# A MetaFormer block on Trainium2: k's chain one slot behind the transposes, first slots ordered one by one, weights loaded and split differently

## The chip, the cores and the metric

The kernel runs on the 8 NeuronCores of one Trainium2 chip. Each core works alone on 4 of the 32 images; there is no traffic between cores. The metric is device time in microseconds (us), that of the slowest core.

## What is computed

```python
def reference(x, w_qkv, w_out, b_out, ln_scale, router_w, router_b, expert_w, expert_b):   # x: (32, 64, 64, 128) f32
    n1 = layernorm(x)                                   # over the 128 channels
    q, k, v = split(n1 @ w_qkv, 3)                      # 4 heads of 32, n = 4096 positions of an image
    q = softmax(q, over the 32 of a head) / sqrt(32)
    k = softmax(k, over the 4096 positions); v = v / n
    out = (q @ (k^T v)) @ w_out + b_out                 # linear attention: k^T v is 32x32 a head
    x = x + layernorm(out) * ln_scale
    t = layernorm(x)
    p = softmax(t @ router_w + router_b)                # 8 experts
    top_p, top_i = top_k(p, 2); top_p = top_p / sum(top_p)
    return x + sum over the two chosen of top_p * (t @ expert_w[e] + expert_b[e])
```

## The kernel before

A core's 4 images are cut into M = 32 tiles of 512 positions (128 partitions x T = 4 groups), G = 8 tiles to an image. All 8 experts are computed for each position and weighed with gates, two of which are not zero. f32 operands are split into two f16 parts (`x1h` and `x1l`, `wq_h` and `wq_l`), and a product is made of three f16 matmuls.

The work is a software pipeline in **slots**. In slot n each engine goes through a written list of steps (`ORDER`), and a step named s works on tile n - LAG[s]. Every engine executes its own list strictly in order; semaphores hold a step until what it reads is there. `PHASES` says from which slot which list holds. Besides, `PREPARE` says in which slot each part of the weights' preparation is done (step `prepare`).

The steps that the text speaks of, with their LAG before:

- `st1` (0, VectorE): moments of the tile of x. `rlog`, `rexp`, `nmean` (ScalarE, each slot): 1/std as exp(-0.5 ln var), and -mean; the trace shows them as `lnv`, `rs`, `nmean`.
- `xn1` (1, GpSimd): normalise. `x1t` (1, TensorE): transpose into bank `t0`. `hi1` (1, ScalarE) and `lo1` (1, VectorE): the f16 parts `x1h` and `x1l`.
- `kt` (1, TensorE): k into bank `pk`. `kmax`, `bound` (1, VectorE): running maximum. `kexp` (2, ScalarE): `ket`. `ket` (2, TensorE): turned back, `ke` (2, ScalarE): copied, `ctx` (2, TensorE) and `csum` (2, VectorE): k^T n1 added up; at the last tile of an image `rk` to `mix` make the matrix that q is multiplied by.
- `q`, `qmax`, `qsub` (8), `qexp`, `qsum`, `qr` (9), `qn`, `qt`, `qtc` (10): q and its softmax. `o`, `st3` (10), `x2`, `st2` (11): attention output, residual. `xn2` to `e2` (12): second normalisation, router, top 2. `e2p` to `gate` (13). `experts`, `weigh`, `prod` (14): the 24 expert matmuls of a tile (L442 to L444), its gate products on ScalarE and VectorE. `pairs`, `ysum`, `y` (15, GpSimd), `store` (16).

So a tile's experts start in slot m + 14: 14 slots fill the pipeline (0 to 13), 18 more slots take in a new tile, and after slot 31 the front steps fall away one after the other.

Banks of PSUM: `t0`, `t1`, `pk`, two of `pq`, three of `px`. The experts turn in the three of `px`; before they start these are lent to others.

The order around the change: SyncE's queue issues the loads of tiles 0 to 3, then the expert and router weights (`we`, `wr`, and their last rows `we_last`, `wr_last` repeated over the partitions), then `wo`, `bo`, `ln_s`, then the other tiles. ScalarE's queue issues `w_qkv` in three column blocks. All of them share the core's 16 DMA engines. GpSimd subtracts the last row from the expert weights (L632, "fold") in slot 4.

```python
LAG = dict(
    st1=0, xn1=1, x1t=1, hi1=1, lo1=1, q=8, kt=1, qmax=8, qsub=8, qexp=9, qsum=9, qr=9, qn=10, qt=10, qtc=10,
```

Of the kernel before, what the change touches and what calls it, by code (L numbers as in the profile page):

```python
# [36 lines left out]
EARLY_O, EARLY_K, EARLY_C = 4, 10, 7  # L37


WARM_UP = 16  # L40
# [7 lines left out]
    sum3=15, pairs=15, ysum=15, y=15, store=16, finish=14,
)

PREPARE = dict(fold=4, cast=5, largest=6, top=7, scale=8, raw=9, high=10, mix=9, low=11, use=11)
# [6 lines left out]
        pe=("mixp qt o x1t experts.0.0 ket kt experts.0.1 experts.1.0 q ctx experts.1.1 prepare experts.2.0 experts.2.1 "  # L58
            "experts.3.0 experts.3.1 x2t cturn rout cv"),
        act=("cnt e2p hi2 kexp hi1 qtc e2 prod.0 rlog prod3 nmean prod.1 cn rexp prod.2 prepare ke shrink prod.3 qexp"),  # L60
        pool=("ysum xn2 gate gc gb xn1 qn y prepare sum3 gap pairs"),
        dve=("qsub x2.0 st1.0 x2.1 weigh.0.0 topi st3.0 weigh.0.1 weigh.0.2 mix st2.0 st1.1 lo1 oh weigh.0.3 weigh.1.0 "
            "prepare weigh.1.1 kmax weigh.1.2 x2.2 qmax weigh.1.3 r2 top bound weigh.2.0 st2.1 weigh.2.1 qsum finish.0 "
            "weigh.2.2 csum rk weigh.2.3 x2.3 st3.1 cm lo2 qr weigh.3.0 weigh.3.1 weigh.3.2 finish.1 weigh.3.3"),
# [943 lines left out]
```

## Time and profile before

| what | value |
|---|---|
| median of 3 runs | 435.96 us (435.29 to 436.15) |
| the profiled execution's own time | 433.67 us |
| span of its slowest core (core 1), and of the fastest (core 5) | 431.9 us, 428.3 us |
| busy over the span: TensorE, VectorE, ScalarE, GpSimd | 91%, 93%, 77%, 83% |
| the chain that ended last, shares | TensorE 62%, VectorE 22%, issue 8%, GpSimd 3% |
| mean granted TensorE clock, core 1 and core 5 | 0.982, 0.988 |

The span runs from the first to the last instruction of a core; the profiled execution's time is 1.8 us longer than it. Times in the rows below are counted from the start of the span. A line number (L442) is that of the kernel printed above. PE is TensorE (PEld its weight loads), DVE VectorE, ACT ScalarE, POOL GpSimd, SP SyncE; SPq and ACTq are instructions of the queue, which issue transfers or wait.

### The profile page before, as it was taken

The numbers are of one execution on the slowest core, as the hardware profiler recorded it, in microseconds if no ns is written. First come the engines' busy times: TensorE is split into PE (matmuls) and PEld (weight loads), VectorE is DVE, ScalarE is ACT, GpSimd is POOL, SyncE is SP. The second block draws the span as 40 slices with busy tenths as digits, with TensorE's granted clock in tenths as the row PEclk, the third lists the DMA queues.
The fourth block names the chain that finished last, engine by engine and source line by source line (L and its number), as shares of the span: only waits on it lengthen the run. The fifth ranks groups of instructions, "written<-read, shape, count | busy, mean of one in ns | idle before, by whom it ended". The sixth has DMA issues, their size and how long they took to land.

```text
span 431.9 us, 10963 instructions; the slowest of 8 cores (428.3 to 431.9 us)
## 1 busy us (share of the span) xinstructions
PE 394.7 (91%) x2714; PEld 258.4 (60%) x2714; DVE 400.3 (93%) x1530; ACT 334.1 (77%) x1064; POOL 356.4 (83%) x553
## 2 busy tenths in 40 slices
PE   6667688889999999999999999999999999999883
PEld 6445567666666666666667666666665555545421
DVE  2587869999999999999999999999999999999987
ACT  2446656569998899999988999999987666787873
POOL 6354626549999899999998999999889888788983
PEclk9689989999999999999999999999999999999999
DMA  7712101000111111111111011100000000010011
GB/s 188 117 40 61 50 24 49 27 2 2 51 50 52 49 50 52 49 50 52 49 50 38 14 52 50 52 24 27 25 27 27 26 26 27 28 46 28 27 49 49
DMA packets 12657, 18.92 MB, mean 44 GB/s; under 512 B 1459, under 2 KB 4531, under 8 KB 12596
## 3 DMA queue, kind: packets, MB, share of 16 engines
q1 hardware_dynamic: 12160, 18.04, 14.1%
q8 instruction: 23, 0.38, 0.3%
q14 instruction: 38, 0.31, 0.2%
q10 hardware_dynamic: 436, 0.20, 0.2%
HBM read 9.84 MB, written 8.39 MB: 42 GB/s over the span
## 4 chain that ended last, share of the span: by engine, by line
PE 62%; DVE 22%; issue 8%; POOL 3%; ACT 2%; DMA 1%; DVEq 0%; ACTq 0%; POOLq 0%
PE t L321 9%; PE px L442 9%; PE px L444 9%; PE px L443 9%; PE pq L404 9%; DVE acc L963 7%; PE t L367 5%; DVE st L811 3%; DVE x L837 2%; PE pk L353 1%; DMA wq<-in_L_conv_w_qkv 1%; PE pk L355 1%; PE pk L354 1%; DVE qsum L863 1%; DVE t L937 1%
## 5 line engine op out<-in xcount | busy, mean ns | idle before, releaser
L563 ACT ACTIVATE prod<-px,gate 128x128 f32<-128x128 f32 x512 | 148.5, 395 | 12.4 <-PE px L444 12.0
L963 DVE SCALAR_TENSOR_TENSOR acc<-px,gate,acc 128x128 f32<-128x128 f32 x324 | 109.7, 339 | 1.3
L442 PE MATMUL px<-we_h,x2h 128*128 128x512 f16 x256 | 96.9, 378 | 5.4 <-DVE acc L963 4.0
L444 PE MATMUL px<-we_h,x2l 128*128 128x512 f16 x256 | 96.9, 379 | 0.0
L443 PE MATMUL px<-we_l,x2h 128*128 128x512 f16 x256 | 96.9, 379 | 0.0
L702 POOL TENSOR_TENSOR prod<-prod 128x1280 f32<-128x1280 f32 (+1 forms) x31 | 84.0, 2711 | 3.7 <-ACT prod L563 3.5
L650 POOL TENSOR_SCALAR xn<-xa,nmean,rs 128x128 f32<-128x128 f32 x128 | 55.7, 450 | 25.8 <-ACT rs L523 25.7
L667 POOL TENSOR_SCALAR xn<-x,nmean,rs 128x128 f32<-128x128 f32 x128 | 55.4, 447 | 0.1
L404 PE MATMUL pq<-mix,qt 128*128 128x256 f32 x224 | 54.8, 387 | 0.5 <-DVE qe L855 0.2
L442 PEld LDWEIGHTS px<-we_h,x2h 128*128 128x128 f16 x256 | 24.8, 97 | 39.8 <-issue 31.2
L404 PEld LDWEIGHTS pq<-mix,qt 128*128 128x128 f32 x224 | 40.5, 189 | 9.5 <-issue 3.7
L710 POOL TENSOR_TENSOR prod<-prod 128x640 f32<-128x640 f32 (+1 forms) x31 | 44.9, 1449 | 0.7
L321 PE MATMUL t<-ident,xn 128*128 128x128 f32 x256 | 40.5, 282 | 4.3 <-POOL xn L650 3.2
L444 PEld LDWEIGHTS px<-we_h,x2l 128*128 128x128 f16 x256 | 24.9, 97 | 30.3
L657 POOL TENSOR_TENSOR qn<-qe,qr 128x512 f32<-128x512 f32 x32 | 33.5, 1047 | 10.2 <-DVE qr L869 10.2
L726 POOL TENSOR_TENSOR acc<-acc,prod 128x512 f32<-128x512 f32 x31 | 39.3, 1267 | 2.8 <-DVE acc L963 0.2
L963 DVE SCALAR_TENSOR_TENSOR acc<-px,gate,x 128x128 f32<-128x128 f32 x108 | 37.0, 343 | 3.1 <-PE px L444 2.1
L367 PE MATMUL t<-xn,ke 128*128 128x129 f32 x256 | 37.2, 290 | 0.2
L482 ACT ACTIVATE ket<-pk,bound,sigma 128x512 f32<-128x512 f32 x32 | 26.9, 841 | 13.3 <-DVE bound L886 11.7
L321 PEld LDWEIGHTS t<-ident,xn 128*128 128x128 f32 x256 | 29.8, 145 | 11.2 <-POOL xn L650 5.3
L367 PEld LDWEIGHTS t<-xn,ke 128*128 128x128 f32 x256 | 33.3, 199 | 3.5 <-ACT ke L494 1.9
L837 DVE SCALAR_TENSOR_TENSOR x<-pq,rs,xa 128x128 f32<-128x128 f32 x112 | 33.7, 338 | 0.0
(143 smaller groups left out, 944.5 us busy)
## 6 DMA issues: line engine op xcount, KB each, us to landing
xa<-in_x SPq DMA_DIRECT2D x32, 256.0 KB, 2.7
out<-acc SPq DMA_DIRECT2D x31, 256.0 KB, 2.0
prod<-in_L_ffn_expert_w SPq DMA_DIRECT2D x2, 512.0 KB, 9.0
out<-acc SPq DMA_DIRECT2D x2, 128.0 KB, 1.7
wq<-in_L_conv_w_qkv ACTq DMA_DIRECT2D x3, 64.0 KB, 4.1
wo<-in_L_conv_w_out SPq DMA_DIRECT2D x1, 64.0 KB, 8.5
bo<-in_L_conv_b_out SPq DMA_DIRECT2D x1, 64.0 KB, 8.6
ln_s<-in_L_conv_ln_scale SPq DMA_DIRECT2D x1, 64.0 KB, 9.6
```

Of the source, the lines that this page charges most:

```text
L321: last = nc.tensor.transpose(dst[:, tile_of(t)], src(t), ident[:, :])
L367: last = mm(ctx_ps(m), ke[:, m % 2, tile_of(t)], xn1[:, m % XN, t, :], start=(t == 0), stop=(t == T - 1))
L404: last = mm(attention_banks(m)[:, t * 2 * P:(t + 1) * 2 * P], qt[:, m % 2, tile_of(t)], mix[:, b % 2, :], start=True, stop=True)
L442: mm(bank, hi, we_h[:, w], start=True, stop=False)
L443: mm(bank, hi, we_l[:, w], start=False, stop=False)
L444: mm(bank, lo, we_h[:, w], start=False, stop=True).then_inc(S["exps" if half else "expv"], 1)
L563: last = af(prod[:, m % 2, e, tile_of(t)], unit_bank(m, 2 * t + 1)[:, e * P:(e + 1) * P], ACT.Copy, scale=gate[:, m % 2, t, HALF + e:HALF ...
L650: last = gp.tensor_scalar(xn1[:, m % XN, t, 0:P], xa[:, m % XA, tile_of(t)], nmean[:, n % 2, LN1 + t:LN1 + t + 1], rs[:, n % 2, LN1 + t:LN ...
L667: last = gp.tensor_scalar(xn2[:, m % 2, tile_of(t)], x2[:, m % X2, tile_of(t)], nmean[:, n % 2, LN2 + t:LN2 + t + 1], rs[:, n % 2, LN2 + t ...
L702: gp.tensor_tensor(prod[:, r, 0:2, groups], prod[:, r, 0:2, groups], prod[:, r, 2:4, groups], ALU.add).then_inc(S["pairs"], 1)
L710: gp.tensor_tensor(prod[:, r, 0, groups], prod[:, r, 0, groups], prod[:, r, 1, groups], ALU.add).then_inc(S["ysum"], 1)
L963: v.scalar_tensor_tensor(out=a, in0=unit_bank(m, 2 * t)[:, e * P:(e + 1) * P], scalar=gate[:, m % 2, t, e:e + 1], in1=x2[:, m % X2, tile_o ...
```

## The change

It has these parts:

1. `kt`, `kmax` and `bound` get LAG 2 in place of 1, and everything behind them but q's steps moves by one: `kexp` to `cm` 3, `o` 11, `x2` 12, `xn2` 13, `gate` 14, `experts` 15, `y` 16, `store` 17. `st1` to `lo1` and `q` to `qtc` stay. There is one slot more.
2. The first tiles' k alternates between `pk` and a half of `pq` (`k_bank`, tiles 1, 3 and 5 in `pq`).
3. ScalarE takes the moments only for the columns that are in use (`moments`): one logarithm instead of two before slot 11. In slots 0 to 2 `nmean`, `rlog` and `rexp` stand ahead of `hi1`.
4. `w_qkv` comes in one transfer; `wo`, `bo`, `ln_s` follow it on ScalarE's queue. SyncE's queue waits for `w_qkv` to land before it issues tile 1. `wq_h` and `wq_l` are made of the 256 columns of q and k alone.
5. The centring of `wo` and `bo` moves from slot 4 into slot 0, behind a wait for their three transfers. The fold is cut into quarters, done by GpSimd in slots 2, 3, 3 and 4. Its two memsets of `x2h` and `x2l` move from ahead of slot 0 to slots 5 to 8.
6. Slots 8 to 14 have a list each. The lists for the main part are unchanged; those of the last slots only lose steps that have no tile there any more. TensorE's 16 warming matmuls become 8.

```diff
-EARLY_O, EARLY_K, EARLY_C = 4, 10, 7
+EARLY_O, EARLY_K, EARLY_C, EARLY_P = 4, 10, 7, 7
-WARM_UP = 16
+WARM_UP = 8
...
-PREPARE = dict(fold=4, cast=5, largest=6, top=7, scale=8, raw=9, high=10, mix=9, low=11, use=11)
+PREPARE = dict(rows=(5, 6, 7, 8), wo=1, fold=(2, 3, 3, 4), cast=5, largest=6, top=7, scale=8, raw=9, high=10, mix=9, low=11, use=12)
...
     "fill": dict(
...
+        pe=("kt ket prepare x1t cv mixp ctx cturn"),
+        act=("kexp prepare shrink rlog ke nmean hi1 cn rexp cnt"),
+        pool=("xn1 prepare"),
+        dve=("st1.0 rk st1.1 mix kmax prepare cm bound lo1 csum"),
...
-PHASES = [(0, 'boot'), (3, 'fill'), (9, 'ramp'), (13, 'main'), (33, 'drain'), (41, 'tail')]
+PHASES = [(0, 'boot'), (3, 'fill'), (8, 'r8'), (9, 'r9'), (10, 'r10'), (11, 'r11'), (12, 'r12'), (13, 'r13'), (14, 'r14'), (15, 'main'), (34, 'drain'), (42, 'tail')]
...
+        def k_bank(m):
+            return "pq" if m < EARLY_P and m % 2 else "pk"
+
+        def k_ps(m):
+            return pq[:, 0:512] if k_bank(m) == "pq" else pk[:, :]
...
+        def moments(n):
+
+            return slice(0 if n < M else T, 3 * T if n >= LAG["st3"] else T)
...
             load(0)
+            sp.wait_ge(S["wq_in"], 16)
             load(1)
...
-                at_least(pe, S["kmax"], m)
-                at_least(pe, S["kexp"], m)
+                take(k_bank(m), (S["kmax"], m + 1), (S["kexp"], m + 1))
...
-            for col, of in ((0, 0), (P, 2 * P), (2 * P, P)):
-                act.dma_start(wq[:, col:col + P], w_qkv[:, of:of + P]).then_inc(S["wq_in"], 16)
+            act.dma_start(wq[:, :], w_qkv).then_inc(S["wq_in"], 16)
+            act.dma_start(wo[:, 0:P], w_out).then_inc(S["wo_in"], 16)
+            act.dma_start(bo[:, 0:P], b_out.partition_broadcast(P)).then_inc(S["wo_in"], 16)
+            act.dma_start(ln_s[:, :], ln_scale.partition_broadcast(P)).then_inc(S["wo_in"], 16)
...
-                    pool.wait_ge(S["w_in"], 16 * 7)
-                    gp.tensor_tensor(we, we, we_last, ALU.subtract).then_inc(S["folded"], 1)
+                for q, at in zip(quarters, PREPARE["fold"]):
+                    if n == at:
+                        pool.wait_ge(S["w_in"], 16 * 4)
+                        gp.tensor_tensor(we[:, q], we[:, q], we_last[:, q], ALU.subtract).then_inc(S["folded"], 1)
```

**GpSimd, from the mask to the fold.** Before, with what each instruction waits for (`s_rows` is the memsets, `s_w_in` the transfers of the weights); a group of four L650 is the `xn1` of one tile, tiles 0 to 3 here.

```order
L620 AFFINE_SELECT head_mask<-head_mask 128x128 [waits s_maskd]
L623 MEMSET x2h 32x2048 [waits s_const]
L625 MEMSET x2l 32x2048 [waits s_rows]
L650 TENSOR_SCALAR xn<-xa,nmean,rs 128x128 [waits s_nmean,s_rs,s_rows]
L650 TENSOR_SCALAR xn<-xa,nmean,rs 128x128 x3
...
L650 TENSOR_SCALAR xn<-xa,nmean,rs 128x128 [waits s_nmean,s_rs]
L650 TENSOR_SCALAR xn<-xa,nmean,rs 128x128 x3
L632 TENSOR_TENSOR prod<-prod 128x1024 [waits s_w_in]
L633 TENSOR_TENSOR wr<-wr,wr_last 128x8
```

The same place in the changed kernel, where L699 is `xn1` and L676 the fold (`prod` is the storage that `we` and `we_last` are kept in):

```order
L662 AFFINE_SELECT head_mask<-head_mask 128x128 [waits s_maskd]
L699 TENSOR_SCALAR xn<-xa,nmean,rs 128x128 [waits s_nmean,s_rs,s_const]
L699 TENSOR_SCALAR xn<-xa,nmean,rs 128x128 x3
L699 TENSOR_SCALAR xn<-xa,nmean,rs 128x128 [waits s_nmean,s_rs]
L699 TENSOR_SCALAR xn<-xa,nmean,rs 128x128 x3
L676 TENSOR_TENSOR prod<-prod 128x256 [waits s_w_in]
L699 TENSOR_SCALAR xn<-xa,nmean,rs 128x128 [waits s_nmean,s_rs]
L699 TENSOR_SCALAR xn<-xa,nmean,rs 128x128 x3
L676 TENSOR_TENSOR prod<-prod 128x256 [waits s_w_in] x2
```

The memsets are gone from here, and the first wait for the weights stands behind the `xn1` of tile 1 instead of tile 3: the `xn1` of tile 2 is now queued behind it.

**ScalarE, one slot of the filling.** Before:

```order
L482 ACTIVATE ket<-pk,bound,sigma 128x512
L473 CAST x1h<-t0 128x512
L516 ACTIVATE lnv<-st,eps 128x4
L517 ACTIVATE lnv<-st,eps 128x8
L530 ACTIVATE nmean<-st 128x12
L523 ACTIVATE rs<-lnv,ln_xs 128x12
L494 COPY ke<-px 128x512
L489 ACTIVATE shrink<-bound 128x1
```

The changed kernel:

```order
L521 ACTIVATE ket<-pk,bound,sigma 128x512
L528 ACTIVATE shrink<-bound 128x1
L556 ACTIVATE lnv<-st,eps 128x4
L533 COPY ke<-px 128x512
L572 ACTIVATE nmean<-st 128x4
L512 CAST x1h<-t0 128x512
L565 ACTIVATE rs<-lnv,ln_xs 128x4
```

`x1h` (step `hi1`) stood right behind `ket` (step `kexp`), ahead of the moments; it now stands behind most of them, and only `rs` follows it.

**TensorE, one slot of the filling.** Before: the transposes into `t0` (step `x1t`), those of `ket`, k, and `ctx`.

```order
L321 MATMUL t0<-ident,xn1 128x128 x4
L321 MATMUL px<-ident,ket 128x128 x4
L353 MATMUL pk<-x1h,wq_h 128x512
L354 MATMUL pk<-x1h,wq_l 128x512
L355 MATMUL pk<-x1l,wq_h 128x512
```

The changed kernel:

```order
L390 MATMUL pq<-x1h,wq_h 128x512
L391 MATMUL pq<-x1h,wq_l 128x512
L392 MATMUL pq<-x1l,wq_h 128x512
L359 MATMUL px<-ident,ket 128x128 x4
L359 MATMUL t0<-ident,xn1 128x128 x4
```

k's three matmuls stood behind the transposes of their own tile; they now open the slot, with the `x1h` and `x1l` that the slot before has made.

## Rows read from the trace of the kernel before

**Rows 1.** Windows of core 1: busy us (instructions) by engine, clock, DMA share, GB/s

```profile
41.50:88.90 47.40, 37.55 (x288) 29.59 (x288) 41.18 (x130) 27.56 (x69) 27.04 (x50) 0.96 0.12 35
88.90:307.10 218.20, 218.16 (x1583) 148.09 (x1584) 215.84 (x855) 195.38 (x625) 207.59 (x319) 1.00 0.12 41
```

**Rows 2.** Line L442 on core 1: duration min/median/max, first and last start us

```profile
L442 PE MATMUL px<-we_h,x2h x256: 376/379/379, 88.9 to 424.5; 128*128 128x512 f16 x128
```

**Rows 3.** Line L442 on core 5

```profile
L442 PE MATMUL px<-we_h,x2h x256: 376/379/379, 85.1 to 420.9; 128*128 128x512 f16 x128
```

**Rows 4.** Timeline of core 1, slots 6 and 7: start, duration, idle before

```profile
35.39 0.66 PE L321 MATMUL t<-ident,xn 128*128 128x128 f32 x4
35.44 0.78 ACT L482 ACTIVATE ket<-pk,bound,sigma 128x512 f32<-128x512 f32 x1 [1.26 <-DVE bound L886]
35.61 0.76 DVE L811 BATCH_NORM_STATS2 st<-xa 128x6 f32<-128x256 f32 x2
36.11 0.58 ACT L473 CAST x1h<-t 128x512 f16<-128x512 f32 x1
...
36.72 0.69 DVE L844 TENSOR_TENSOR x1l<-t,x1h 128x512 f16<-128x512 f32 x1 [0.35 <-ACT x1h L473]
...
37.11 0.30 ACT L523 ACTIVATE rs<-lnv,ln_xs 128x12 f32<-128x12 f32 x1
...
37.52 1.73 POOL L650 TENSOR_SCALAR xn<-xa,nmean,rs 128x128 f32<-128x128 f32 x4 [2.17 <-ACT rs L523]
...
38.53 0.68 DVE L874 TENSOR_REDUCE kmax<-pk 128x1 f32<-128x512 f32 x1
39.24 0.22 DVE L886 SCALAR_TENSOR_TENSOR bound<-kmax,sigma,bound 128x1 f32<-128x1 f32 x1
...
39.38 0.34 DVE L897 SCALAR_TENSOR_TENSOR csum<-csum,shrink,t 128x129 f32<-128x129 f32 x1
39.50 0.78 ACT L482 ACTIVATE ket<-pk,bound,sigma 128x512 f32<-128x512 f32 x1 [1.42 <-DVE bound L886]
```

**Rows 5.** Timeline of core 1 where the fold runs

```profile
24.06 2.48 DVE L886 SCALAR_TENSOR_TENSOR bound<-kmax,sigma,bound 128x1 f32<-128x1 f32 x1
24.18 2.34 POOL L632 TENSOR_TENSOR prod<-prod 128x1024 f32<-128x1024 f32 x1
```

**Rows 6.** DMA issues of core 1: engine, count, KB, us from issue to landing

```profile
wq<-in_L_conv_w_qkv ACTq DMA_DIRECT2D x3, 64.0 KB, 4.1
...
wr_last<-in_L_ffn_router_w SPq DMA_DIRECT2D x1, 4.0 KB, 12.1
```

**Rows 7.** Timeline of core 1, two issues of SyncE's queue: start, duration

```profile
0.80 1.80 SPq L269 DMA_DIRECT2D xa<-in_x  x4
...
4.68 3.94 SPq L279 DMA_DIRECT2D wr_last<-in_L_ffn_router_w  x1
```

**Rows 8.** Window of core 1 while the weights land

```profile
8.00:16.00 8.00, 3.68 (x19) 2.46 (x19) 4.45 (x14) 2.97 (x8) 2.25 (x6) 0.87 0.93 111
```

**Rows 9.** VectorE's groups of core 1: busy us, mean ns, idle before

```profile
L849 DVE TENSOR_REDUCE qmax<-pq 128x16 f32<-128x512 f32 x32 | 21.7, 677 | 0.0
L863 DVE TENSOR_REDUCE qsum<-qe 128x16 f32<-128x512 f32 x32 | 21.4, 668 | 0.0
L855 DVE TENSOR_TENSOR qe<-pq,qmax 128x512 f32<-128x512 f32 x32 | 21.3, 665 | 0.0
...
L869 DVE RECIPROCAL qr<-qsum 128x16 f32<-128x16 f32 x32 | 7.5, 235 | 0.0
```

**Rows 10.** Windows of core 1, one tile's experts each: tiles 17, 25, 26, 27

```profile
284.80:296.20 11.40, 11.40 (x85) 7.71 (x83) 11.40 (x46) 10.35 (x35) 11.27 (x18) 1.00 0.07 25
...
369.10:379.30 10.20, 9.67 (x65) 5.37 (x65) 10.15 (x45) 7.41 (x26) 8.46 (x13) 1.00 0.07 26
379.30:388.50 9.20, 8.74 (x54) 4.86 (x54) 9.18 (x45) 7.39 (x26) 8.61 (x13) 1.00 0.06 21
388.50:397.00 8.50, 8.50 (x52) 4.76 (x52) 8.43 (x42) 6.28 (x23) 7.68 (x11) 1.00 0.03 11
```

More of the change, by code:

```diff
@@ L57 @@
     "boot": dict(
[L58 to L64, printed above, removed]
+        pe=("prepare x1t kt"),
@@ new lines @@
+        act=("kexp prepare shrink rlog ke nmean hi1 cn rexp cnt"),
+        pool=("xn1 prepare"),
+        dve=("st1.0 rk st1.1 mix kmax prepare cm bound lo1 csum"),
+    ),
+    "r8": dict(
+        pe=("prepare kt mixp ket q x1t cv ctx cturn"),
+        act=("shrink kexp rlog cn cnt nmean rexp prepare ke hi1"),
+        pool=("prepare xn1"),
+        dve=("st1.0 cm st1.1 kmax mix prepare bound qmax lo1 qsub rk csum"),
+    ),
+    "r9": dict(
+        pe=("ket prepare kt cturn mixp x1t ctx q cv"),
+        act=("kexp ke cnt qexp shrink rlog nmean rexp prepare cn hi1"),
+        pool=("xn1 prepare"),
+        dve=("st1.0 st1.1 kmax qsum bound lo1 mix rk qmax cm csum qsub prepare qr"),
+    ),
@@ new lines @@
+    "r10": dict(
+        pe=("x1t mixp ket kt ctx q cturn prepare qt cv"),
+        act=("shrink prepare kexp hi1 ke qexp nmean rlog rexp cn cnt qtc"),
+        pool=("prepare xn1 qn"),
+        dve=("st1.0 prepare lo1 st1.1 kmax qsum csum qr rk bound mix qmax cm qsub"),
+    ),
+    "r11": dict(
+        pe=("cv x1t q ket mixp kt o cturn prepare ctx qt"),
+        act=("kexp hi1 qexp prepare ke cn rlog rexp qtc nmean cnt shrink"),
+        pool=("xn1 qn prepare"),
+        dve=("prepare st1.0 st1.1 lo1 cm qmax mix qsum qsub qr kmax st3.0 rk st3.1 bound csum"),
+    ),
@@ new lines @@
+    "r12": dict(
+        pe=("q qt prepare cturn o x1t mixp ket kt cv ctx"),
+        act=("shrink qexp kexp qtc hi1 nmean ke rlog cnt prepare cn rexp"),
+        pool=("qn xn1 prepare"),
+        dve=("mix rk st1.0 x2.0 x2.1 x2.2 x2.3 qmax st2.0 st2.1 qsum cm st1.1 st3.0 st3.1 qr lo1 kmax prepare qsub bound "
+            "csum"),
+    ),
+    "r13": dict(
+        pe=("qt x1t q kt x2t o prepare rout ket cv ctx mixp cturn"),
+        act=("cnt cn qexp prepare kexp qtc hi1 shrink hi2 ke rlog nmean rexp e2"),
+        pool=("qn xn1 prepare xn2 gap"),
+        dve=("x2.0 x2.1 x2.2 qsum x2.3 qr st1.0 qmax lo1 mix rk kmax lo2 st1.1 prepare st2.0 st2.1 top st3.0 st3.1 qsub "
+            "bound topi csum oh cm"),
+    ),
@@ L83 @@
+    "r14": dict(
+        pe=("mixp q kt qt x1t o x2t ket rout cturn ctx cv prepare"),
+        act=("kexp prepare cnt qexp hi1 qtc e2p shrink hi2 ke rlog rexp cn nmean e2"),
+        pool=("qn xn1 prepare xn2 gb gc gate gap"),
+        dve=("x2.0 qmax rk x2.1 x2.2 x2.3 qsum st1.0 st2.0 st2.1 kmax st3.0 bound lo1 lo2 st1.1 mix st3.1 r2 qr top qsub "
+            "cm topi prepare csum oh"),
     ),
@@ L105 @@
[L105 to L109 removed]
+        pe=("experts.0.0 experts.0.1 experts.1.0 prepare x2t experts.1.1 experts.2.0 o rout experts.2.1 experts.3.0 "
+            "experts.3.1"),
```

136 lines of the change are left out of this document (63 added, 73 removed).

## The prediction

> **What bounds the kernel now.** I read it in three stretches. First the line of the expert matmuls: on core 1, the slowest, the first one starts at 88.9 us [rows 2], so 88.9 us pass before the stage that costs most begins. Then the windows: from 88.9 to 307.1 TensorE is busy for 218.16 of 218.20 us and VectorE for 215.84 [rows 1]; one tile takes 11.4 us there with both of them full [rows 10]. The reader should see that nothing is to be had in that stretch unless work leaves it. Late in the kernel, where no tile comes in any more, VectorE is the bound: 10.15 of 10.20 us for tile 25 [rows 10]. Before 88.9 the view to read is the timeline. In a slot of the filling [rows 4] no engine is full; what sets the pace is a ring: `ket` on ScalarE at 35.44, behind it `x1h` at 36.11, `x1l` on VectorE at 36.72, k on TensorE, `kmax` at 38.53, `bound` at 39.24, and the next `ket` at 39.50. One turn is 4.06 us, and each member waits for the one before: ScalarE idles 1.42 us until `bound`. GpSimd's `xn` hangs on this ring through `rs`, and idles 2.17 us before it. From slot 8 on (41.5 us) q, the attention and the router come in, and VectorE is busy for 41.18 of 47.40 us [rows 1]: that part is nearly VectorE's already, with 6.2 us of idle time.
>
> So the kernel is: 88.9 us of start, a full middle, a VectorE end. The change touches the start and, by one slot's shift, the end.
>
> **The ring is cut.** With k's matmuls opening the slot on the parts made in the slot before, `kmax`, `bound` and `ket` no longer stand between one tile's `x1h` and the next. What is left is the ring of the normalisation: `rs` (0.30) to `xn` (1.73) to the transposes (0.66) to `x1h` (0.58) and back to `rs`, since ScalarE now has `rs` right behind `x1h` [rows 4]. That is 3.27 us, and with the handovers that the same rows show (0.11 from the end of `rs` to `xn`, some 0.05 each at the others, less the overlap of 0.1 between two ScalarE instructions) 3.4 us. The other engines fit under it: VectorE has 0.76 + 0.68 + 0.22 + 0.69 + 0.34 = 2.7 us in such a slot. A slot of the filling thus costs 3.4 instead of 4.06 or more, 0.66 less; over slots 3 to 7 that is 3.3 us.
>
> **The fold's block goes.** On core 1 the 0.22 us `bound` took 2.48 us because GpSimd ran the fold of 2.34 us from 24.18 on [rows 4, 5]; the ring stood for 2.3 us. Cut in quarters, one piece can hold VectorE for about 2.34 / 4 = 0.6 us. Core 5, where the first expert matmul starts at 85.1 [rows 3], is 3.8 us ahead of core 1; I take 2.3 of these to be this block. It is a gain on the slowest core, not on the fastest.
>
> **A new wait: the fold stands two slots earlier than its data allow.** This is the term that the expected gain has to pay. GpSimd's first piece of the fold now stands behind `xn` of tile 1 and ahead of `xn` of tile 2, and it waits for all four weight transfers. Before, the last of these was issued at 4.68 and landed 12.1 us later, at 16.8 [rows 6, 7]. When will it land now? The lower bound is 16.8: from 8 to 16 us the DMA engines are busy for 0.93 of the time [rows 8], so the bytes and not the issue times set the landing. The upper bound adds the whole delay of the issues: SyncE's queue waits for `w_qkv`, 4.1 us from its issue at 0.8 [rows 6], so tile 1 is issued at 4.9 where it was at about 1.25 (four issues in 1.80 us from 0.80 on, [rows 7]); 3.7 us later, so 20.5. I take the middle, 18.6, since `wo`, `bo` and `ln_s` now also go ahead of the weights. Call it W.
>
> Without this wait `xn` of tile 2 would be free at about 14, by my estimate: it follows `rs` of slot 2, and slots 0 and 1 should be done some 2 us earlier than before, as `w_qkv` lands earlier and GpSimd's memsets are gone from the front. So GpSimd stands for 4 to 5 us, and behind it on its queue are all later `xn`; for them wait the transposes, `x1h` and `rs`. From W on: a piece of the fold 0.6, `xn` 1.73, transposes 0.66, `x1h` 0.58, `rs` 0.30: `rs` of slot 3 ends at W + 3.9. The two pieces behind it (1.2 us) are hidden under the transposes and ScalarE, and so is the last. Four more slots of 3.4 are 13.6, and I add 0.7 for slot 6, in which the preparation's maximum over all expert weights stands ahead of `bound` on VectorE. So slot 7's `rs` ends at W + 18.2 = 36.8. Without the wait it would be 33.1 (`rs` of slot 1 at 11, six slots of 3.4, and 1.7 for slot 6 and a stretch at the lower clock). Before it was 41.5 on core 1, which is where the window of slot 8 and later begins [rows 1].
>
> **Slots 8 to 14.** They were six and are seven. VectorE's work in them was 41.2 us. It gets one more tile's moments (0.76), `csum` (0.34), two more `x1l` (1.38), one more `qmax` and `qsub` (0.68 + 0.67) and one more `qsum` and `qr` (0.67 + 0.24) [rows 4, 9]: 4.7 us more. The quartered scaling and splitting of the weights on GpSimd gives some 0.7 back by the same kind of block as above. The idle time of 6.2 us I put at 3.5, since each slot has a list of its own and the chain at the end of the first image is spread over two slots; its bounds are 1.5 and 6.2. So 41.2 + 4.7 - 0.7 + 3.5 = 48.7, and the first expert matmul starts at 36.8 + 48.7 = 85.5 on an undisturbed core. The slowest of eight I put 1 us later, where it was 3.8 behind core 5: 86.5, that is 2.4 us earlier than 88.9.
>
> **The middle costs what it did.** Its lists are unchanged and every step keeps its distance to the experts but those that now run a slot further ahead of them (moments to `x1l`, and q's). `pq` for k and the single logarithm end before it. Zero, with TensorE full as the cover: no wait that is added there has room to show unless it stops TensorE itself.
>
> **The end.** Because these steps are one slot further ahead of the experts, one tile's worth of them leaves the full part and was paid for in the start (the 4.7 above). What this gives back is read from where the same steps fell away before: without q, `qmax` and `qsub` a tile went from 10.20 to 9.20, without `qsum` from 9.20 to 8.50 [rows 10]. Now each happens one tile earlier: 1.0 + 0.7 us. The last tile's four transposes also leave one tile earlier where TensorE is full, and they take it about 0.1 us apiece (0.66 for four with the latency of the last [rows 4]): 0.4 us. Together 2.1 us.
>
> **The sum.** 431.9 - 2.4 - 2.1 = 427.4 us of span. The profiled execution took 433.67, so 429.2 by its own time. The median of the three runs is 435.96, 2.3 above that execution; with the same distance the prediction is 431.5 us, 1.0% less.
>
> **The rivals.** *The fold doesn't wait.* If W is below 14.6, the start runs by its own ring: `rs` of slot 7 at 33.1 instead of 36.8, 3.7 us less, and 427.8 us. Against it speak the 16.8 of before and the 0.93 of DMA share; for it, that `w_qkv` comes in longer pieces and that nothing but tile 0 runs beside it. A partly hidden wait lies between, and slots 8 to 14 with only 1.5 us idle give another 2 us, down to 426. I give this group 0.25. The Trainium skill, "DMA: Bandwidth & Descriptors", section "Anatomy of one DMA — SWDGE (gpsimd) path", has a transfer (issued from GpSimd there) cost about 2.0 us plus its bytes at 436 GB/s; by that the three tiles and the 1 MB of weights behind `w_qkv` would be there at about 4.9 + 2.0 + 4.2 = 11 us, and the wait would not exist. The trace disagrees for these transfers: 111 GB/s in the window from 8 to 16 us [rows 8].
>
> *No change.* W at its upper bound (+1.9) and all 6.2 us of idle time kept (+2.7) eat the gain of 4.5: 436.1. Or the block on core 1 that I count as a gain only moves to another core. 0.13.
>
> *Slower.* One mechanism: the wait for the weights. Each us of W beyond 18.6 is a us of span, as nothing on GpSimd can pass it. Break-even is W = 23.1, 6.3 us later than before; 1.5 beyond it give 437.5. It would take the broadcast of the weights' last row, already the slow part, to be slowed further by the two broadcasts of `bo` and `ln_s` ahead of it. I see no row that makes 6.3 us of that. 0.10 with everything else of that sign.
>
> *The forecast itself*, 429 to 434: 0.52.
>
> A difference of 0.2% (0.9 us) is about what a measurement of this kernel can tell from none. Faster: 0.52 + 0.25 + half of the 0.13, so 0.83; the same 0.08; slower 0.09. The range from 426.5 to 435.5 takes in the first two cases but for their edges.
>
> **What would show it.** In the profile of the changed kernel: `ket` to `ket` in slots 4, 5 and 7 at 3.4 us apart with GpSimd's `xn` back to back with `rs`; GpSimd idle for 4 to 5 us ahead of L676, released by the landing of the weights, at 17 to 20.5; no `bound` above 0.9 us; L479, the first expert matmul, starting at 85 to 87; 11.4 us a tile in the middle, 9.2 already for tile 25. I would be wrong if the first expert starts before 84 (the wait is not there) or after 89, or if the middle's tiles change their 11.4 us.

## The result, and the profile after

The changed kernel took **432.27 us** (median of 4 runs, 431.64 to 432.53) beside 435.62 us before (4 runs, 435.17 to 436.15): ratio 0.992, 95% interval 0.9902 to 0.9939. The prediction was 431.5 us, with a range from 426.5 to 435.5. The profiled execution took 431.64 us by its own time; its slowest core is core 3 with a span of 429.9 us, and all eight lie between 427.7 and 429.9 (before: 428.3 to 431.9). So the spans of the two profiles differ by 2.0 us, and the medians by 3.35. The other 1.35 us can't be read from two profiles: that of before is an execution 1.95 us under the median of 435.62, that of after one 0.63 under its own. The ratios here and below leave out the executions in which the cores of a die ran slower throughout, at a lower granted clock.

The first and last start of the expert matmuls, L479 now, on core 3 and on core 5 (against [rows 2, 3]):

```profile
L479 PE MATMUL px<-we_h,x2h x256: 376/379/379, 88.3 to 422.5; 128*128 128x512 f16 x128
```
```profile
L479 PE MATMUL px<-we_h,x2h x256: 376/379/379, 88.1 to 421.9; 128*128 128x512 f16 x128
```

The slowest core starts its experts 0.6 us earlier than the slowest did before (88.9), but core 5 starts 3.0 later (85.1). The cores have become alike, at the pace of the slow ones.

The timeline of core 3 from slot 6 to slot 7 (start, duration, idle before and its releaser), against [rows 4]:

```profile
32.96 0.77 ACT L521 ACTIVATE ket<-pq,bound,sigma 128x512 f32<-128x512 f32 x1
33.16 1.73 POOL L699 TENSOR_SCALAR xn<-xa,nmean,rs 128x128 f32<-128x128 f32 x4 [0.70 <-ACT rs L565]
...
34.54 0.69 DVE L923 TENSOR_REDUCE kmax<-pk 128x1 f32<-128x512 f32 x1
...
35.15 1.21 DVE L826 TENSOR_REDUCE wmax<-prod 128x1 f32<-128x1024 f32 x1
...
35.64 0.59 ACT L512 CAST x1h<-t 128x512 f16<-128x512 f32 x1
36.12 0.30 ACT L565 ACTIVATE rs<-lnv,ln_xs 128x4 f32<-128x4 f32 x1
...
36.53 1.73 POOL L699 TENSOR_SCALAR xn<-xa,nmean,rs 128x128 f32<-128x128 f32 x4 [0.70 <-ACT rs L565]
36.58 0.78 ACT L521 ACTIVATE ket<-pk,bound,sigma 128x512 f32<-128x512 f32 x1 [0.16 <-DVE bound L935]
```

From `xn` to `xn` is 3.37 us, and GpSimd idles 0.70 of them where it idled 2.17. `kmax` no longer stands between two `x1h`. Even with the 1.21 us of `wmax` in front of it, `bound` holds ScalarE for only 0.16 us.

The opening of core 3 shows the price. It is the timeline again; SPq is SyncE's queue:

```profile
0.79 4.65 SPq L309 DMA_DIRECT2D xa<-in_x  x4
...
2.19 0.45 ACTq L504 DMA_DIRECT2D ln_s<-in_L_conv_ln_scale  x1
...
5.48 2.87 SPq L316 DMA_DIRECT2D prod<-in_L_ffn_expert_w  x1
...
9.96 4.71 SPq L320 DMA_DIRECT2D wr_last<-in_L_ffn_router_w  x1
11.40 0.29 DVE L793 TENSOR_REDUCE mean_w<-wo 128x1 f32<-128x128 f32 x1 [6.11 <-DMA ln_s<-in_L_conv_ln_scale]
...
15.41 0.30 ACT L565 ACTIVATE rs<-lnv,ln_xs 128x4 f32<-128x4 f32 x1
...
18.85 0.30 ACT L565 ACTIVATE rs<-lnv,ln_xs 128x4 f32<-128x4 f32 x1
...
22.35 0.73 POOL L676 TENSOR_TENSOR prod<-prod 128x256 f32<-128x256 f32 x1 [4.61 <-DMA wr_last<-in_L_ffn_router_w]
22.70 0.39 DVE L935 SCALAR_TENSOR_TENSOR bound<-kmax,sigma,bound 128x1 f32<-128x1 f32 x1
23.06 1.73 POOL L699 TENSOR_SCALAR xn<-xa,nmean,rs 128x128 f32<-128x128 f32 x4
...
24.76 1.41 POOL L676 TENSOR_TENSOR prod<-prod 128x256 f32<-128x256 f32 x2
...
26.03 0.30 ACT L565 ACTIVATE rs<-lnv,ln_xs 128x4 f32<-128x4 f32 x1
```

Two waits are to be seen. VectorE stood 6.11 us in slot 0 until `ln_s` was there at 11.4, with `sigma`, `wq_h` and the moments of tile 1 queued behind it: `rs` of slot 1 ended at 15.7, on core 1 before at 12.7. And GpSimd stood 4.61 us ahead of the fold's first piece until 22.35, with the `xn` of tile 2, whose `rs` had ended at 19.15, behind it. The first wait is not the same on all cores: on cores 1, 2, 5 and 7 `ln_s` landed at 7.6 to 8.7 us and slot 1 ended at 11.9 to 13.0. There GpSimd stood 5.7 to 7.1 us for the weights, and slot 3 ended no earlier than on the others, but for core 7. The DMA issues have the times from issue to landing in their last column; that of `wr_last` alone stands under them, from the view of its tile on core 3:

```profile
wq<-in_L_conv_w_qkv ACTq DMA_DIRECT2D x1, 192.0 KB, 3.4
wo<-in_L_conv_w_out ACTq DMA_DIRECT2D x1, 64.0 KB, 3.1
bo<-in_L_conv_b_out ACTq DMA_DIRECT2D x1, 64.0 KB, 6.4
ln_s<-in_L_conv_ln_scale ACTq DMA_DIRECT2D x1, 64.0 KB, 9.2
```
```profile
DMA to landing us min/median/max: 12.3/12.3/12.3
```

The windows of core 3 (busy us by engine, clock, DMA share, GB/s) from slot 8 to the first expert and from there on, and then those of tiles 17, 25, 26 and 27 (against [rows 1, 10]):

```profile
39.90:88.30 48.40, 39.61 (x317) 31.77 (x317) 44.12 (x139) 30.32 (x74) 31.03 (x62) 0.96 0.16 43
88.30:306.50 218.20, 218.16 (x1580) 147.58 (x1581) 215.35 (x853) 195.49 (x622) 206.41 (x315) 1.00 0.14 40
```
```profile
284.50:295.90 11.40, 11.40 (x85) 7.74 (x83) 11.02 (x44) 10.20 (x34) 11.27 (x18) 1.00 0.07 25
368.20:377.40 9.20, 8.57 (x54) 4.88 (x54) 9.16 (x44) 7.26 (x25) 8.61 (x13) 1.00 0.04 14
377.40:386.40 9.00, 8.51 (x53) 4.82 (x53) 8.34 (x40) 6.47 (x24) 8.16 (x12) 1.00 0.07 28
386.40:395.00 8.60, 8.16 (x50) 4.46 (x50) 8.56 (x46) 6.07 (x22) 7.11 (x10) 1.00 0.06 22
```

The middle is as full as before and a tile is 11.40 us in it. Tile 25 already takes 9.2 where it took 10.2; tile 26 takes 9.0, which was 9.2.

In slots 8 to 14 core 3 is not typical. The same ten microseconds of it and of core 4:

```profile
50.00:60.00 10.00, 8.86 (x63) 6.45 (x60) 7.17 (x18) 6.25 (x13) 6.40 (x11) 0.83 0.23 54
```
```profile
50.00:60.00 10.00, 8.34 (x66) 6.13 (x66) 7.81 (x20) 6.15 (x13) 6.50 (x11) 1.00 0.17 54
```

TensorE's granted clock was 0.83 in them on core 3, that is, for about a third of the time it was at the lower of its two levels, 1.2 GHz, and else at 2.4. From `rs` of slot 7 to the first expert took 48.35 to 48.4 us on the three cores with such a dip (0, 3 and 6), and 47.4 to 47.5 on the five without. Core 1 of before had one in the same window (0.83), and took 47.5 us where the others took 46.8 to 46.9. The variants a, d, f and i below, which have the same stretch, bear it out: 48.2 to 48.5 us on every core with a dip and 47.4 to 47.5 on every one without.

### The profile page after: what moved, and what is told of

It is laid out like the page before. It is cut to its first block and busy times, and to the rows that moved or that the text cites. A ratio compares the mean times of both kernels' runs of the same rounds, so it can differ in the third digit from the quotient of the medians.

```text
span 429.9 us, 10930 instructions; the slowest of 8 cores (427.7 to 429.9 us)
## 1 busy us (share of the span) xinstructions
PE 390.2 (91%) x2698; PEld 254.5 (59%) x2698; DVE 397.8 (93%) x1530; ACT 333.4 (78%) x1045; POOL 358.3 (83%) x568
## 5 line engine op out<-in xcount | busy, mean ns | idle before, releaser
L605 ACT ACTIVATE prod<-px,gate 128x128 f32<-128x128 f32 x512 | 149.8, 399 | 14.0 <-PE px L481 12.7
L479 PE MATMUL px<-we_h,x2h 128*128 128x512 f16 x256 | 96.9, 378 | 5.6 <-DVE acc L1012 4.5
L699 POOL TENSOR_SCALAR xn<-xa,nmean,rs 128x128 f32<-128x128 f32 x128 | 55.6, 449 | 18.9 <-ACT rs L565 16.8
L479 PEld LDWEIGHTS px<-we_h,x2h 128*128 128x128 f16 x256 | 24.8, 97 | 39.8 <-issue 30.8
L404 PEld LDWEIGHTS t<-xn,ke 128*128 128x128 f32 x256 | 32.1, 195 | 4.0 <-ACT ke L533 3.8
L480 PEld LDWEIGHTS px<-we_l,x2h 128*128 128x128 f16 x256 | 24.9, 97 | 10.3
```

The lines of the kernel that those rows point to most:

```text
L404: last = mm(ctx_ps(m), ke[:, m % 2, tile_of(t)], xn1[:, m % XN, t, :], start=(t == 0), stop=(t == T - 1))
L479: mm(bank, hi, we_h[:, w], start=True, stop=False)
L480: mm(bank, hi, we_l[:, w], start=False, stop=False)
L605: last = af(prod[:, m % 2, e, tile_of(t)], unit_bank(m, 2 * t + 1)[:, e * P:(e + 1) * P], ACT.Copy, scale=gate[:, m % 2, t, HALF + e:HALF ...
L699: last = gp.tensor_scalar(xn1[:, m % XN, t, 0:P], xa[:, m % XA, tile_of(t)], nmean[:, n % 2, LN1 + t:LN1 + t + 1], rs[:, n % 2, LN1 + t:LN ...
```

## The experiments

The orders gained in the filling, and something in the opening took most of it back. **Theory 1:** GpSimd's wait for the expert weights, ahead of `xn` of tile 2, sets the start. **Theory 2:** the wait for `ln_s` in slot 0 sets it. If neither were true, the slots after 8 would have to be. Each kernel was timed beside the one of before on its chip; before took 434.58 (a, b, c, e), 434.64 (d, f, g, h) and 435.18 us (i, f again). Ratios are those to it; letters are short for the kernels. The changed kernel was not timed beside them; b and h, which can't be told from it in the total, stand there for it at 432.10 and 431.99 us.

**a: the fold one slot later.**

```diff
-PREPARE = dict(..., wo=1, fold=(2, 3, 3, 4), ...)
+PREPARE = dict(..., wo=1, fold=(3, 4, 4, 4), ...)
```

> The changed kernel with the four quarters of the fold in slots 3, 4, 4 and 4 instead of 2, 3, 3 and 4, nothing else. Theory 1 (GpSimd's wait for the expert weights ahead of xn of tile 2 sets the start): xn of tile 2 starts right behind rs of slot 2, at about 19.3 us instead of 23.1, the wait for the weights moves behind it and shrinks to under 1.5 us; slot 4 costs GpSimd 4.0 us; rs of slot 7 ends near 37.5 instead of 39.9 and the first expert matmul starts 2 to 2.5 us earlier; 430 us. Theory 2 (VectorE's wait in slot 0 for w_out, b_out and ln_scale sets it, the fold only fills time that is lost anyway): no change, 432.3. Theory 3 (VectorE's work in slots 8 to 14 sets it): rs of slot 7 earlier, the first expert matmul not.

Measured: 429.98 us, ratio 0.9886 (0.9865 to 0.9908). The first expert on core 1, and the waits of core 7, the slowest (us in total, times, longest):

```profile
L479 PE MATMUL px<-we_h,x2h x256: 376/379/379, 83.8 to 417.6; 128*128 128x512 f16 x128
```
```profile
ACT wq_h L623 <- DVE sigma L804: 8.0, 1, 8.0
...
DVE mean_w L793 <- DMA ln_s<-in_L_conv_ln_scale: 6.5, 1, 6.5
```

Core 1, whose slot 1 ended at 12.7, has its `xn` of tile 2 at 16.2 and the first expert at 83.8, 4.0 us earlier than in the changed kernel. Core 7 has slot 1 at 16.1 and starts its experts at 86.8. Slots 8 to 14 took what they did in the changed kernel (47.4 to 47.5 us on seven cores), so what slot 7 gains the first expert gains too. So the fold's wait was the binding one, and behind it stands the wait for `ln_s`, which takes 3 us of the gain on those cores where it is long.

**b: the centring, with its wait, in slot 3** (the eight instructions of VectorE on `wo`, `bo` become a function of their own).

```diff
-PREPARE = dict(..., wo=1, ...)
+PREPARE = dict(..., wo=3, ...)
...
-                dve.wait_ge(S["wo_in"], 16 * 3)
...
+            def centre_wo():
+                dve.wait_ge(S["wo_in"], 16 * 3)
```

> The changed kernel with the centring of w_out and b_out, and its wait for their three transfers, in slot 3 instead of slot 0. Theory 1: rs of slot 1 ends 2 to 5 us earlier (near 11 instead of 12 to 16), but xn of tile 2 still waits for the expert weights until 20 to 22 us, so the first expert matmul starts when it did, within 0.5 us; GpSimd's idle time ahead of the fold grows by the 2 to 5 us; 432.3. Theory 2: the whole start moves by 2 to 5 us, 428 to 430.

Measured: 432.10 us, ratio 0.9944 (0.9923 to 0.9966), not to be told from the changed kernel, and 2.1 us above a on the same chip. On core 7 slot 1 ended at 10.4, 5 us earlier than on core 3 of the changed kernel, and all of it was lost in front of the fold:

```profile
21.85 0.72 POOL L676 TENSOR_TENSOR prod<-prod 128x256 f32<-128x256 f32 x1 [9.61 <-DMA wr_last<-in_L_ffn_router_w]
22.56 1.73 POOL L699 TENSOR_SCALAR xn<-xa,nmean,rs 128x128 f32<-128x128 f32 x4
```

The idle time is 9.61 us instead of 4.61 and ends at 21.85, where it ended at 22.35. Theory 2 falls as the binding cause: a wait in front of a later and longer wait cost nothing here.

**c: b, and all of the preparation a slot later or more** (`fold=(4, 4, 5, 5)`, `largest` 7, `top` 8, `scale` 9, `use` 13).

```diff
-PREPARE = dict(..., wo=1, fold=(2, 3, 3, 4), cast=5, largest=6, top=7, scale=8, raw=9, high=10, mix=9, low=11, use=12)
+PREPARE = dict(..., wo=3, fold=(4, 4, 5, 5), cast=6, largest=7, top=8, scale=9, raw=10, high=11, mix=9, low=12, use=13)
```

> The kernel of the run before with, besides, the preparation of the expert weights one to two slots later: fold in slots 4, 4, 5 and 5, and everything after it one slot later. Neither wait stands in the first slots. Theory 1 and 2 together: GpSimd waits for the weights in slot 4 for at most 2 us; rs of slot 7 ends near 35 instead of 39.9, the first expert matmul starts 4 to 5 us earlier, 428 us. If the loads of tiles 1 to 3, which now wait for w_qkv to land, are late next: rs of slot 1 still ends at 12 or later, and the gain is 3 us, 429.5. Theory 3: rs of slot 7 is earlier and the first expert matmul is not, 432.

Measured: 436.30 us, ratio 1.0039 (1.0028 to 1.005): slower than before, far from the 428 expected. The filling did gain (`rs` of slot 7 at 36.6 us on core 3 instead of 39.9), but the first expert started at 92.2. GpSimd in slot 10 of core 3:

```profile
46.83 3.64 POOL L682 TENSOR_SCALAR prod<-prod,wscale 128x256 f32<-128x256 f32 x4 [6.07 <-DVE wscale L841]
50.44 0.31 POOL L684 TENSOR_SCALAR wr<-wr,wscale 128x8 f32<-128x8 f32 x1
50.74 0.44 POOL L699 TENSOR_SCALAR xn<-xa,nmean,rs 128x128 f32<-128x128 f32 x1
```

In that slot's list the preparation stands ahead of `xn1`. Its scaling, moved there, holds the engine for 6.07 + 3.6 us in front of `xn`. TensorE stood 7.7 us for that `xn`, and its granted clock over slots 8 to 14 was 0.91, where it is 0.96 in the changed kernel on core 3. I had moved a step by its slot number, and it came out in the wrong place of another list.

**e: the orders alone.** The lists, lags, banks and moments of the changed kernel; the loading, the memsets, the uncut fold and the centring (in slot 4) of before.

```diff
+PREPARE = dict(rows=(), wo=4, fold=(4,), cast=5, ...)
...
-            sp.wait_ge(S["wq_in"], 16)
...
+            sp.dma_start(wo[:, 0:P], w_out).then_inc(S["wo_in"], 16)
...
-            act.dma_start(wq[:, :], w_qkv).then_inc(S["wq_in"], 16)
+            for col in (0, P, 2 * P):
+                act.dma_start(wq[:, col:col + P], w_qkv[:, col:col + P]).then_inc(S["wq_in"], 16)
```

> The changed kernel with its loading and preparation put back: w_qkv in three column blocks, no wait of SyncE's queue, w_out, b_out and ln_scale behind the expert weights and centred in slot 4, the fold whole in slot 4, GpSimd's two memsets ahead of slot 0. The lags, the banks, the single logarithm and the lists stay. If the slots' orders are what gains and the loading what loses (theory 1 and 2): rs of slot 3 ends at 20 to 22 us as in the kernel before, the slots behind it take 3.4 us but the one with the fold 5 to 6, rs of slot 7 near 38, the first expert matmul at 86 to 87, so 0 to 1.5 us better than the changed kernel. If the loading is what gains: slower than the changed kernel by 2 us or more.

Measured: 430.12 us, ratio 0.9896 (0.9877 to 0.9916). The orders alone are worth 4.5 us, more than the whole change, which was 0.992 (the two intervals overlap a little; beside b on its chip it is 2.0 us less). `wr_last` landed at 15.7 to 17.7 us. Slot 5 took 6.0 to 7.3 us, for the uncut fold and for the centring, which stands on VectorE's list in slot 4 ahead of `bound` and `x1l`; core 2 had the 7.3 and started its experts at 86.6.

The slots behind show something else. From `rs` of slot 7 to the first expert took 46.7 to 46.8 us on every core, 0.7 less than in the changed kernel on a core at full clock. Nearly all of it lies in slot 10, 5.03 us on core 0 instead of 5.66 on core 4 of the changed kernel. Its `xn` stands behind GpSimd's scaling of the expert weights, which is in four pieces in the changed kernel (first line, core 4) and in one in e (second line, core 0):

```profile
44.10 3.65 POOL L682 TENSOR_SCALAR prod<-prod,wscale 128x256 f32<-128x256 f32 x4
```
```profile
41.38 2.86 POOL L686 TENSOR_SCALAR prod<-prod,wscale 128x1024 f32<-128x1024 f32 x1
```

The quarters take GpSimd 0.8 us longer. In b and f, which have them too, slot 10 takes 5.64 to 5.66 us as in the changed kernel.

**d: the changed kernel without the wait on SyncE's queue.**

```diff
             load(0)
-            sp.wait_ge(S["wq_in"], 16)
             load(1)
```

> The changed kernel without the wait of SyncE's queue for w_qkv: tiles 1 to 3 and the expert weights are issued at once. Theory 1 says that the landing of the expert weights sets the start, and that it went from 16.8 us to 20 to 22 mainly by this wait: then the last router row lands 2.5 to 3.5 us earlier, near 18.5, xn of tile 2 and the first expert matmul with it, as far as VectorE's slot 0 allows (its wait for ln_scale stays, so rs of slot 2 not before 16 to 19); 430 us. If the DMA engines' bytes set the landing, it stays within 1 us of 21 and the time at 432.3.

Measured: 430.18 us, ratio 0.9901 (0.9883 to 0.9918). `wr_last` landed at 17.3 to 19.2 us (18.2 in the mean of eight cores) instead of 19.6 to 22.3 (21.5). GpSimd on core 1:

```profile
18.88 0.73 POOL L675 TENSOR_TENSOR prod<-prod 128x256 f32<-128x256 f32 x1 [0.42 <-DMA wr_last<-in_L_ffn_router_w]
19.96 1.73 POOL L698 TENSOR_SCALAR xn<-xa,nmean,rs 128x128 f32<-128x128 f32 x4 [0.35 <-ACT rs L564]
```

The wait is 0.42 instead of 4.61 us, and the `xn` of tile 2 now follows its `rs`, which is late for `ln_s`. One line of the change made the last weight land 3.3 us later. By the ratios alone d can't be told from the changed kernel (the intervals overlap); beside h on its chip it is 1.8 us less.

**h: one bank for k** (`EARLY_P` = 0).

```diff
-EARLY_O, EARLY_K, EARLY_C, EARLY_P = 4, 10, 7, 7
+EARLY_O, EARLY_K, EARLY_C, EARLY_P = 4, 10, 7, 0
```

> The changed kernel with k in its one bank for the first tiles too (EARLY_P = 0). It tells whether the second bank carries any of the shorter slot. If the ring of the normalisation alone sets the pace (rs, xn, transposes, x1h: 3.4 us), k's matmuls, which then wait for ket's reading of the bank in the same slot, still hide: slots 4, 5 and 7 at 3.4 us and no change, 432.3. If the bank counts: TensorE stands for ket in every slot, and the transposes behind k's matmuls with it, only once ket and k's matmuls (0.8 + 0.8) no longer fit beside xn's 1.73; I expect 0 to 0.3 us a slot, 432.3 to 433.5.

Measured: 431.99 us, ratio 0.994 (0.9925 to 0.9955), the changed kernel's within the interval. Slots 5 and 6 take 3.46 us (`rs` starts at 30.70, 34.16 and 37.62 on core 6) instead of 3.37, and slot 7 takes 3.81 instead of 3.48. So the second bank is worth about 0.5 us over these three slots. The total doesn't show it: the last weight landed 0.8 us earlier in the mean in this profile (20.7 us instead of 21.5), and whether that belongs to the change isn't known.

**f: both waits out of the way.** The changed kernel with `w_qkv` in one transfer, no wait on the queue, `wo`, `bo`, `ln_s` behind the expert weights on SyncE's queue, the centring in slot 4 and the fold one slot later.

```diff
+PREPARE = dict(rows=(5, 6, 7, 8), wo=4, fold=(3, 4, 4, 4), cast=5, ...)
...
-            sp.wait_ge(S["wq_in"], 16)
...
+            sp.dma_start(wo[:, 0:P], w_out).then_inc(S["wo_in"], 16)
+            sp.dma_start(bo[:, 0:P], b_out.partition_broadcast(P)).then_inc(S["wo_in"], 16)
+            sp.dma_start(ln_s[:, :], ln_scale.partition_broadcast(P)).then_inc(S["wo_in"], 16)
```

> The changed kernel's orders, one transfer of w_qkv, quartered fold and spread memsets, but with every wait of the loading taken out of the first slots: no wait of SyncE's queue, w_out, b_out and ln_scale behind the expert weights, centring in slot 4, fold in slots 3, 4, 4, 4. By theory 1 and 2 each start-up wait is the landing of what is waited for: the last router row lands at 16 to 17.5, rs of slot 1 near 11, rs of slot 2 near 13.5, rs of slot 3 near 17, rs of slot 7 near 34, the first expert matmul at 81 to 82: 425 us, better than both kernels and than all so far. If instead w_qkv lands late again (7.7 us with three tile loads beside it): 1.5 us less of it, 426.5. Theory 3: 429 or more.

Measured: **428.11 us, ratio 0.9854 (0.9833 to 0.9875)**, and 428.15 us, ratio 0.986 (0.9834 to 0.9886), when it was run again beside i: the fastest kernel here, 0.7% or some 3 us under the changed one by the two ratios. It was expected at 425. Slot 1 ends at 9.4 to 10.4 us, `wr_last` lands at 14.2 to 17.6 (15.9 in the mean), and the first experts start at 81.3 to 84.5. On core 3, the slowest, the next wait stands in slot 4:

```profile
21.05 0.76 DVE L863 BATCH_NORM_STATS2 st<-xa 128x6 f32<-128x256 f32 x2 [2.67 <-DMA xa<-in_x]
```

Tile 4's input, queued behind the weights, is late. But that wait is over 1 us on four cores only (2, 3, 4 and 7), and another loss stands on all eight: slot 5 took 4.6 to 6.5 us where the changed kernel has 3.4. In a, with the same fold, it took 3.95. The rest is the centring, which I had moved into slot 4 and which stands there ahead of `bound` and `x1l` on VectorE, and on some cores the clock. Core 5, at full clock and without the wait for tile 4 (its slot 5 took 4.95 us):

```profile
21.78 0.70 DVE L811 TENSOR_SCALAR wo<-wo,mean_w 128x128 f32<-128x128 f32 x1
...
23.64 0.68 DVE L896 TENSOR_TENSOR x1l<-t,x1h 128x512 f16<-128x512 f32 x1
...
24.43 0.38 PE L392 MATMUL pq<-x1h,wq_h 128*128 128x512 f16 x1 [1.88 <-issue]
```

`x1h` had ended at 21.93, and `x1l` came 1.7 us behind it; k's matmuls, which open TensorE's list, stand for `x1l`, and the transposes behind them. Cores 0, 3 and 6, with a granted clock of 0.57 to 0.79 from 22 to 30 us, have the slots of 5.9 to 6.5 us.

**g: f, with the preparation a slot later and its steps moved within the lists** (GpSimd's slot 10 and VectorE's slot 9).

```diff
+PREPARE = dict(rows=(5, 6, 7, 8), wo=4, fold=(4, 4, 5, 5), cast=6, largest=7, top=8, scale=9, raw=10, high=11, mix=9, low=12, use=13)
...
-        pool=("prepare xn1 qn"),
+        pool=("xn1 qn prepare"),
```

> The kernel of the run before with the preparation of the expert weights one to two slots later still (fold in slots 4, 4, 5, 5 and all after it one slot later), and with the two steps that stood in its way in the slower attempt moved: GpSimd's prepare of slot 10 behind xn and qn, VectorE's prepare of slot 9 ahead. If what made that attempt slow was only GpSimd standing 6.1 us at the head of slot 10 for VectorE's scale, it is now within 1 us of the run before or better by up to 1.5 (no piece of the fold before slot 4); if the later preparation itself costs, it is slower by 2 us or more.

Measured: 429.69 us, ratio 0.9887 (0.987 to 0.9905). The stall of c is gone, but from `rs` of slot 7 to the first expert it takes 49.9 to 51.4 us where f takes 47.4 to 48.3, so later preparation still costs on that stretch. Part of it is the clock: cores 1, 2, 3 and 5 took 49.9 to 50.1 us, 1.6 to 1.8 more than f on a core with a dip (48.3), and cores 0, 4, 6 and 7, which stood at the lower level about twice as long (0.93 over the stretch on core 0, 0.97 on core 1), 51.2 to 51.4. In the total g is 1.6 us above f, between the two outcomes expected. Which of its steps costs them isn't separated.

**i: tile 4's input ahead of the last expert weights,** and the centring in slot 5; else f.

```diff
+            load(4)
             sp.dma_start(we_last.rearrange("c (e n) -> c e n", e=E),
```

> Tile 4's input is issued ahead of the last expert weights on SyncE's queue, and wo's centring stands in slot 5; all else is as in the kernel with the weights behind. Theory: what slot 4 lost there was its wait for its own input (2.7 us on core 3, where the tile landed at some 21 us behind the weights). By it tile 4 lands at about 13, VectorE has no wait for it ahead of slot 4's first step, the rstd of slot 7 ends 1.5 to 2.5 us earlier (32 to 34.5 us), and the time is 426 to 427 us. Rival: tile 4's transfer pushes the last router row back by as much as it gains, and GpSimd's wait at the fold grows; then the time is the same as that kernel's within 0.5 us (428.1), or later.

> The kernel with the weights behind, once more beside the other: 428.1 us on the chip of its first run, ratio 0.985; within 0.002 of that ratio here, rstd of slot 7 at 34 to 36 us and the first expert at 81 to 84.5 us.

Measured: i 428.31 us, ratio 0.9855 (0.983 to 0.988), beside f again with 428.15 us. The rival holds: `wr_last` lands at 16.7 to 21.7 us instead of 14.1 to 17.2, and on core 2 of i GpSimd stands for it again.

```profile
21.35 0.72 POOL L676 TENSOR_TENSOR prod<-prod 128x256 f32<-128x256 f32 x1 [6.80 <-DMA wr_last<-in_L_ffn_router_w]
22.06 1.75 POOL L699 TENSOR_SCALAR xn<-xa,nmean,rs 128x128 f32<-128x128 f32 x4
```

On cores 1, 3 and 5 `rs` of slot 7 came 0.5 to 0.6 us earlier than in f again, on cores 0, 2 and 4 it came 1.9 to 3.2 later, on core 7 0.5 later, on core 6 no differently. What tile 4 gains the fold pays. And the centring's loss only moved: slot 5 took 3.94 us and slot 6 4.20 on cores 1, 3, 5, 6 and 7. No kernel has the loading of f and the centring elsewhere than in slots 4 and 5.

## Why the prediction was right, and where its terms were off

**The ring is cut: right.** 3.4 us a slot was predicted; slots 4, 5 and 6 of core 3 took 3.37, 3.36 and 3.36 us from `rs` to `rs`, and slot 7, behind VectorE's `wmax`, 3.48. Of the 0.7 us put on slot 6 only 0.1 appeared. What a slot cost before was read from slot 7 alone: slots 4 and 6 took 3.9 us, slot 5 4.8 and slot 7 4.06 on most cores. On cores 2, 5 and 7 slot 4 still took 4.3 to 4.6 us, at a granted clock of 0.70 to 0.77 from 24 to 32 us.

**The fold's block goes: right.** The `bound` beside the first piece of the fold took 0.39 us, not 2.48, and a piece 0.73. The 2.3 us were read rightly: before, slot 4 took 6.17 us on cores 1 and 2, whose `bound` took 2.48, and 3.9 on the other six, whose `bound` took 0.25 or less. The rest of core 1's 3.8 us behind core 5 was 0.8 at slot 3, 0.1 in slot 5 and 0.6 in slots 8 to 13, where core 1 had its dip of the clock. The eight spans now lie within 2.2 us instead of 3.6. One `bound` of core 3 took 0.95 us, at 39.2; such a one stood there before as well (0.94 us at 47.9 on core 1).

**The new wait: the mechanism right, its size too small.** W was put at 18.6 with 20.5 as its upper bound; the last weight landed at 22.3 on core 3. The time from issue to landing was the one assumed, 12.3 us against 12.1, and the issue moved from 4.68 to 9.96, by 5.3 us, where the bound had 3.7 for it; the issue of the first expert weights alone occupied the queue for 2.87 us. But the issue time is not the cause by itself: on core 1 that issue took 0.43 us and `wr_last` was issued at 8.53, 3.85 later than before, and it landed at 22.0 all the same, after 13.5 us. What failed is the size of W itself. The lower bound took the wait of the queue at nothing, since the bytes were to set the landing, and the middle, 1.8 us above it, was to cover the three transfers too. Without the queue's wait (d) the mean landing over the cores is 18.2 instead of 21.5 us, so 3.3 of its 3.7 us came through. With the three transfers behind the weights as well (f, whose fold and centring are also moved) it is 15.9, so they make another 2.3. The prediction had no bound with both in it. Before, the mean was 15.3; the 16.8 it started from was the latest core. Behind W the chain was as worked out: `rs` of slot 3 at W + 4.0 (3.9 predicted), that of slot 7 at W + 17.6 (18.2). The slot 7 it gives is 39.9 instead of 36.8.

**"Slots 0 and 1 should be done some 2 us earlier": wrong.** On core 3 they were done 3 us later, and on none more than 0.8 us earlier than on core 1 before. The centring in slot 0 waits for `ln_s`, whose landing I did not price, though part 5 of the change named the wait; it came 9.2 us after its issue. b shows that this cost nothing here, as it was covered by the wait for the weights; a shows that it costs 3 us once that cover is gone.

**Slots 8 to 14: the sum near, its terms not.** 48.7 us predicted, 48.4 measured on core 3, of which 0.9 is the dip of the clock; at full clock it was 47.4 to 47.5. VectorE's work in it was 44.1 us where I had 45.2 (41.2 + 4.7 - 0.7). The 0.7 that the quartered scaling and splitting were to give back have the wrong sign: with the scaling in one piece (e) the stretch is 0.7 us shorter, and VectorE's work is 43.84 us either way on a core at full clock. No run has the scaling and splitting alone in one piece: e differs in the memsets and the loading too.

**"2.4 us earlier" at the first expert: too much.** It is 0.6: 88.3 instead of 86.5. Slot 7 was 3.1 us late, slots 8 to 14 at full clock gave 1.2 back, and of the 1 us put on for the slowest core the dip of the clock made 0.9: 3.1 - 1.2 - 0.1 is the missing 1.8.

**The middle at nothing: right,** 18 tiles in 207.3 us before and 207.6 on core 3 after. **The end: right but for 0.3 us.** From the first expert of tile 18 to the end it was 135.7 us on core 1 and is 133.9 to 134.0 on every core, 1.8 less instead of 2.1. Tile 25 gave its 1.0 us and tile 18, with the transposes, 0.3 of its 0.4 (10.59 instead of 10.91 us), but tile 26 only 0.13 of its 0.7 (9.05 instead of 9.18). Tiles 20 to 22 together gave 0.3 that I had not counted.

**The sum.** In spans -0.6, +0.3 and -1.8 make 2.1 (429.9 measured, to the 2.0 shown; 427.4 predicted). By time it is 432.27, 0.8 above the prediction: the spans' 2.5 us too many were made up for by 1.7, since the median lies 0.6 us above the profiled execution, where I had kept the 2.3 of before. So that the median is so near to the forecast is in part luck: the steps gave 2.0 us of span where 4.5 were forecast.

**The rivals.** "The fold doesn't wait" was put at 427.8 us. That was not the changed kernel; f, where it waits 0 to 3.2 us, is at 428.1. By the cost of a transfer in the Trainium skill, "DMA: Bandwidth & Descriptors", section "Anatomy of one DMA — SWDGE (gpsimd) path", the estimate was that the weights would be there at about 11 us. No run here bears that out: the last one landed at 19.6 us or later in the changed kernel, and at 13.8 at the earliest in any profile (core 0 of before). "No change" asked for W at its upper bound; W went beyond it by 1.8 us, and the gain was still 0.8%, since slots 8 to 14 took 48.4 and not the 51.4 us that this rival supposed. "Slower" had its break-even at W = 23.1, 0.8 us from what core 3 shows. So the wait came nearer to it than a chance of 0.10 says.
